# Wide attention: softmax sums packed into one square and spread after inversion, with a bank for the keys

**Profile.** The page is one execution under the profiler, slowest core; times in us unless marked ns, Lnnn a source line. Parts: engine busy times, 40 slices in busy tenths (PEclk is TensorE's granted clock), DMA queues, the critical chain, the costliest instruction groups (busy, mean ns, idle before and its releaser), DMA issues. The chain is left out here.

```text
span 2333.1 us, 42162 instructions
## 1 busy us (share of the span) xinstructions
PE 1950.4 (84%) x12511; PEld 992.0 (43%) x12666; DVE 1704.4 (73%) x3962; ACT 1054.4 (45%) x1981; POOL 642.1 (28%) x1132
## 2 busy tenths in 40 slices
PE   4887878868589888989898888749998989979996
PEld 2444444436334444535453444412333333237774
DVE  5777777757577777686878787678888888735666
ACT  1555555645144343333433343216666666634442
POOL 1222222226145444554545454410000000000000
PEclk8999999979699999999999999979999999989998
DMA  2000000030122221222222222000000000000000
GB/s 55 20 11 12 11 12 11 11 76 19 41 67 60 52 69 49 60 54 58 63 55 54 54 68 55 15 9 11 11 11 10 10 10 10 1 1 5 9 9 14
DMA packets 91745, 71.85 MB, mean 31 GB/s; under 512 B 22240, under 2 KB 89440, under 8 KB 91616
## 3 DMA queue, kind: packets, MB, share of 16 engines
q1 hardware_dynamic: 91616, 70.25, 12.3%
HBM read 8.60 MB, written 2.10 MB: 5 GB/s over the span
## 5 line engine op out<-in xcount | busy, mean ns | idle before, releaser
L1617 ACT ACTIVATE wide_probs<-banks 128x512 f32<-128x512 f32 (+1 forms) x384 | 201.3, 526 | 334.0 <-PE banks L1738 330.4
L499 ACT ACTIVATE last_probs<-banks 128x512 f32<-128x512 f32 x512 | 282.8, 596 | 150.2 <-PE banks L662 117.5
L372 DVE TENSOR_REDUCE last_neg_max<-banks 128x2 f32<-128x1024 f32 x256 | 309.5, 1222 | 52.8 <-PE banks L568 48.0
L1443 DVE TENSOR_REDUCE wide_neg_max<-banks 128x1 f32<-128x128 f32 (+3 forms) x512 | 229.7, 470 | 67.9 <-PE banks L1639 65.9
L499 ACT ACTIVATE first_probs<-banks 128x512 f32<-128x512 f32 (+1 forms) x384 | 190.8, 524 | 185.5 <-PE banks L662 184.8
L372 DVE TENSOR_REDUCE first_neg_max<-banks 128x2 f32<-128x256 f32 (+3 forms) x256 | 203.6, 821 | 67.9 <-PE banks L572 65.7
L1458 DVE RECIPROCAL wide_inverse<-banks 128x128 f32<-128x128 f32 x256 | 241.4, 946 | 9.7 <-PE banks L1662 9.4
L1738 PE MATMUL banks<-wide_q,wide_k 128*128 128x512 bf16 (+2 forms) x1016 | 203.4, 303 | 6.9 <-DMA wide_q<-wide_max_t 4.2
L1651 PE MATMUL banks<-wide_probs,wide_v 128*64 128x512 f32 (+3 forms) x1024 | 181.2, 454 | 3.2 <-POOL wide_probs L1418 3.2
L662 PE MATMUL banks<-last_q_alone,last_qkt 128*128 128x512 bf16 x483 | 165.8, 385 | 19.2 <-ACT last_probs L499 9.0
L1738 PEld LDWEIGHTS banks<-wide_q,wide_k 128*128 128x128 bf16 x1024 | 79.8, 98 | 202.1 <-ACT wide_probs L1617 95.3
(11 more groups left out here) (276 smaller groups left out, 3586.3 us busy)
## 6 DMA issues: line engine op xcount, KB each, us to landing
wide_q<-wide_part_high SPq DMA_DIRECT2D x128, 128.0 KB, 2.4
wide_k<-wide_part_high SPq DMA_DIRECT2D x256, 64.0 KB, 2.0
wide_q<-wide_part_low SPq DMA_DIRECT2D x128, 64.0 KB, 2.0
wide_k<-wide_part_low SPq DMA_DIRECT2D x128, 64.0 KB, 2.0
first_q_alone<-first_qkt SPq DMA_DIRECT2D x28, 128.0 KB, 2.5
last_q_alone<-last_qkt SPq DMA_DIRECT2D x28, 128.0 KB, 2.6
first_q_alone<-first_max_t SPq DMA_DIRECT2D x128, 2.0 KB
wide_q<-wide_max_t SPq DMA_DIRECT2D x128, 2.0 KB
```

Source lines behind the costliest of these rows:

```text
L372: nc.vector.tensor_reduce(s.neg_max[:, g, c, 2 * half:2 * half + 2], PS[:, bank:bank + 2, 0:keys], AX.X, ALU.max, negate=True).then_inc(s. ...
L499: nc.scalar.activation(s.probs[:, n % KEPT * GH + j, 0:width], PS[:, ST + j % 2, 0:width], ACT.Exp, scale=scale).then_inc(s.exp_done.sem, 1)
L1443: nc.vector.tensor_reduce(s.neg_max[:, p, c, a:a + 1], PS[:, n % 2, 0:P * (c + 1)], AX.X, ALU.max, negate=True).then_inc(s.row_max.sem, 1)
L1617: nc.scalar.activation(s.probs[:, sub, 0:width], PS[:, ST + i % 2, 0:width], ACT.Exp, scale=scale).then_inc(s.exp_done.sem, 1)
```

**Old kernel.**

| what | us |
|---|---|
| median of 3 runs | 2342.39 (2338.79 to 2342.66) |
| the profiled execution | 2334.81 |
| its span in the profile | 2333.1 |
| TensorE busy in the span | 1950.4 (84%) |
| VectorE busy in the span | 1704.4 (73%) |
| ScalarE busy in the span | 1054.4 (45%) |
| GpSimd busy in the span | 642.1 (28%) |

**Computes.**

```python
# x: (8, 512, 128); four stages, each x = x + _layernorm(stage(_layernorm(x)))
x = x + _layernorm(_L0_attn_ref(_layernorm(x, axis=-1), ...), axis=-1)   # 16 heads of 8, causal
x = x + _layernorm(_L0_ffn_ref(_layernorm(x, axis=-1), ...), axis=-1)
x = x + _layernorm(_L1_attn_ref(_layernorm(x, axis=-1), ...), axis=-1)   # the wide attention
x = x + _layernorm(_L1_ffn_ref(_layernorm(x, axis=-1), ...), axis=-1)    # narrow attention, 4 experts

def _L1_attn_ref(x, Wq, Wk, Wv, Wo, gamma, beta):   # 16 heads of 64, D = 128, S = 512
    q = jnp.einsum('bsd,hde->bhse', x, Wq)          # k, v likewise
    scores = jnp.einsum('bhse,bhte->bhst', q, k)
    causal = jnp.tril(jnp.ones((S, S), dtype=bool))
    scores = jnp.where(causal, scores / jnp.sqrt(jnp.float32(E)), -jnp.inf)
    attn = jax.nn.softmax(scores, axis=-1)
    out = jnp.einsum('bhst,bhte->bhse', attn, v)
    heads = out.transpose(0, 2, 1, 3).reshape(B, S, H * E)
    y = x + heads @ Wo
    mu = jnp.mean(y, axis=-1, keepdims=True)
    var = jnp.mean(jnp.square(y - mu), axis=-1, keepdims=True)
    return (y - mu) * jax.lax.rsqrt(var + LN_EPS) * gamma + beta
```

**Patch.** The exponentials' sums of a pair (2 heads x 512 queries) are no longer repeated on 128 partitions while they are summed. Products with a selector of 32 columns, which alternate between the two heads, put them into one 128x128 square, one quarter of the partitions for each tile of queries. One reciprocal inverts that square. Four products with further selectors spread the inverse over the 128 partitions of both heads, into the same bank of PSUM, and VectorE multiplies by it from there. Since one operand now comes from PSUM, ScalarE first copies the attention's products to SBUF, and they need one PSUM bank in place of two. The free bank goes to the key projection, which leaves the shared bank. GpSimd builds the selectors at the start of the stage.

```diff
@@ -1233,12 +1233,17 @@
         self.sums = sb("sums", [P, 2, 2, SEQ])
-        self.inverse = sb("inverse", [P, SEQ])
+        self.head_rows = sb("head_rows", [P, 2, QUAD])
+        self.spread_rows = sb("spread_rows", [P, TILES, P])
+        self.compact = sb("compact", [P, P])
+        self.raw = sb("raw", [P, 2, SEQ])
         self.y, self.y_norm = sb("y", [P, TILES, D]), sb("y_norm", [P, TILES, D])
-        self.cleared, self.ready = sig("cleared"), sig("ready")
+        self.cleared = sig("cleared")
         self.link = sig("link")
...
         self.stage_written, self.stage_read = sig("stage_written"), sig("stage_read")
+        self.keys_written, self.keys_read = sig("keys_written", PAIRS), sig("keys_read", PAIRS)
+        self.raw_kept = sig("raw_kept", PAIRS)
         self.xn_ready = sig("xn_ready")
...
@@ -1312,8 +1319,10 @@
 
-    ST, OUT, SUMS, STAGE = 2, 4, 6, 7
+    ST, OUT, KEYS, SUMS, STAGE = 2, 4, 5, 6, 7
+    SPREAD = 5
     FILLS = PAIRS * TILES * 2
+    first_banks = OUT, SUMS, SUMS
     out_t = core.X1[:, :, :].rearrange("p (a c) d -> p a (c d)", a=PAIRS)
...
@@ -1336,7 +1345,7 @@
                     sp.dma_start(s.q[other, 0, at, a, :], low).then_inc(s.placed[p].sem, 16)
-                stage.after(sp, f"k{p}")
+                sp.wait_ge(s.keys_read.sem, s.keys_read.at(t, p + 1))
                 for a in range(2):
...
@@ -1430,7 +1439,20 @@
                 s.norm2.power(nc, pool, BATCH - 1)
 
-            one_by_one(pool, lambda: s.norm.power(nc, pool, 0), turn, after)
+            def before():
+                s.norm.power(nc, pool, 0)
+                nc.gpsimd.memset(s.head_rows[:, :, :], 0.0)
+                nc.gpsimd.memset(s.spread_rows[:, :, :], 0.0).then_inc(s.selectors_ready.sem, 1)
+                pool.wait_ge(s.selectors_ready.sem, 1)
+                for a in range(2):
+                    nc.gpsimd.memset(s.head_rows[:, a, a::2], 1.0)
+                for c in range(TILES):
+                    rows = s.spread_rows[:, c, :].rearrange("p (a e) -> p a e", a=2)
+                    last = nc.gpsimd.affine_select(out=rows, in_=rows, compare_op=ALU.not_equal, fill=1.0,
+                                                   base=-QUAD * c, pattern=[[-1, 2], [0, HD64]], channel_multiplier=1)
+                last.then_inc(s.selectors_ready.sem, 1)
+
+            one_by_one(pool, before, turn, after)
 
         @block.vector
@@ -1448,29 +1470,27 @@
                                             s.max_parts[:, p, :, :, 0], ALU.subtract).then_inc(s.max_ready.sem, 1)
 
-            def invert(t, p, c):
-
-                first = isinstance(t, int) and t * PAIRS + p == 0
-                if c == 0:
-                    dve.wait_ge(s.sums_done.sem, s.sums_done.at(t, p + 1))
-                    if not first:
-                        dve.wait_ge(s.out_t_ready.sem, s.out_t_ready.at(t, p))
-                nc.vector.reciprocal(s.inverse[:, c * P:(c + 1) * P], PS[:, SUMS, c * P:(c + 1) * P]).then_inc(
-                    s.inverted.sem, 1)
+            def invert(t, p):
+
+                dve.wait_ge(s.sums_done.sem, s.sums_done.at(t, p + 1))
+                if not (isinstance(t, int) and t * PAIRS + p == 0):
+                    dve.wait_ge(s.spread_done.sem, s.spread_done.at(t, p))
+                nc.vector.reciprocal(s.compact[:, :], PS[:, SUMS, 0:P]).then_inc(s.inverted.sem, 1)
 
             def keep_products(t, p):
 
-                dve.wait_ge(s.inverted.sem, s.inverted.at(t, TILES * (p + 1)))
-                nc.vector.tensor_tensor(out_t[:, p, :], PS[:, OUT + p % 2, :], s.inverse[:, :], ALU.mult).then_inc(
+                dve.wait_ge(s.raw_kept.sem, s.raw_kept.at(t, p + 1))
+                dve.wait_ge(s.spread_done.sem, s.spread_done.at(t, p + 1))
+                nc.vector.tensor_tensor(out_t[:, p, :], s.raw[:, p % 2, :], PS[:, SUMS, :], ALU.mult).then_inc(
                     s.out_t_ready.sem, 1)
 
             def finish_pair(pair, sub, t, kind):
 
-                back, c = {3: (1, 0), 4: (1, 1), 5: (1, 2), 0: (2, 3), 1: (2, TILES)}.get(sub, (0, 0))
+                back = {3: 1, 1: 2}.get(sub, 0)
                 if back and (pair >= back or kind != "first"):
                     t_of, p = (t, pair - back) if pair >= back else (t - 1, pair - back + PAIRS)
-                    if c < TILES:
-                        invert(t_of, p, c)
+                    if back == 1:
+                        invert(t_of, p)
                     else:
                         keep_products(t_of, p)
@@ -1486,9 +1506,9 @@
                     dve.wait_ge(s.high_ready.sem, s.high_ready.at(t, n + 1))
-                    nc.vector.tensor_tensor(s.part_low[:, n % 2, p % 2, :], PS[:, stage.bank(name + str(p)), :],
-                                            s.part_high[:, n % 2, p % 2, :], ALU.subtract).then_inc(
-                                                s.stage_read.sem, 1)
+                    bank, read = (KEYS, s.keys_read) if name == "k" else (stage.bank(name + str(p)), s.stage_read)
+                    nc.vector.tensor_tensor(s.part_low[:, n % 2, p % 2, :], PS[:, bank, :],
+                                            s.part_high[:, n % 2, p % 2, :], ALU.subtract).then_inc(read.sem, 1)
                 elif name == "wo":
...
@@ -1568,12 +1586,17 @@
                     n = 2 * p + (name == "k")
-                    stage.drain(act, name + str(p))
+                    if name == "k":
+                        act.wait_ge(s.keys_written.sem, s.keys_written.at(t, p + 1))
+                        bank = KEYS
+                    else:
+                        stage.drain(act, name + str(p))
+                        bank = stage.bank(name + str(p))
                     if p >= 2:
...
                         act.wait_ge(s.placed[p - 2].sem, s.placed[p - 2].at(t, 0))
-                    nc.scalar.activation(s.part_high[:, n % 2, p % 2, :], PS[:, stage.bank(name + str(p)), :], ACT.Copy).then_inc(
+                    nc.scalar.activation(s.part_high[:, n % 2, p % 2, :], PS[:, bank, :], ACT.Copy).then_inc(
                         s.high_ready.sem, 1)
@@ -1586,10 +1609,19 @@
 
+            def keep_raw(t, p):
+
+                act.wait_ge(s.pv_done.sem, s.pv_done.at(t, nu * (p + 1)))
+                if p >= 2:
+                    act.wait_ge(s.out_t_ready.sem, s.out_t_ready.at(t, p - 1))
+                elif not (isinstance(t, int) and t == 0):
+                    act.wait_ge(s.out_t_ready.sem, s.out_t_ready.at(t, p - 1))
+                nc.scalar.activation(s.raw[:, p % 2, :], PS[:, OUT, :], ACT.Copy).then_inc(s.raw_kept.sem, 1)
+
             def keep_first_v(p):
...
                 act.wait_ge(s.first_v.sem, p + 1)
-                nc.scalar.activation(s.v[:, p, :, :, :].rearrange("p c a e -> p (c a e)"), PS[:, OUT + p, :],
+                nc.scalar.activation(s.v[:, p, :, :, :].rearrange("p c a e -> p (c a e)"), PS[:, first_banks[p], :],
                                      ACT.Copy).then_inc(s.first_v_kept.sem, 1)
...
@@ -1616,15 +1648,18 @@
                         nc.scalar.activation(s.probs[:, sub, 0:width], PS[:, ST + i % 2, 0:width], ACT.Exp,
                                              scale=scale).then_inc(s.exp_done.sem, 1)
+                        if sub == 2 and (pair or kind != "first"):
+                            keep_raw(t if pair else t - 1, (pair - 1) % PAIRS)
                         for name, ahead, p in s.beside(pair, sub, kind):
                             step(stage, name, t + ahead, p)
 
-            one_by_one(act, before, turn, lambda: None)
+            one_by_one(act, before, turn, lambda: keep_raw(BATCH - 1, PAIRS - 1))
 
         @block.tensor
...
             pe.wait_ge(core.constants_ready.sem, core.constants_ready.per_turn)
             pe.wait_ge(core.weights_c.sem, core.weights_c.per_turn)
+            pe.wait_ge(s.selectors_ready.sem, 2)
 
             def row_scores(t, n, first):
@@ -1644,11 +1679,11 @@
                 start = isinstance(t, int) and t == 0
                 pe.wait_ge(s.masked.sem, s.masked.at(t, n + 1))
-                if u == 0 and not (start and p < 2):
-                    pe.wait_ge(s.out_t_ready.sem, s.out_t_ready.at(t, p - 1))
+                if u == 0 and not (start and p == 0):
+                    pe.wait_ge(s.raw_kept.sem, s.raw_kept.at(t, p))
                 for i, (k, q0, at, width) in enumerate(units[u]):
                     for a in range(2):
-                        last = nc.tensor.matmul(PS[HD64 * a:HD64 * (a + 1), OUT + p % 2, q0:q0 + width],
+                        last = nc.tensor.matmul(PS[HD64 * a:HD64 * (a + 1), OUT, q0:q0 + width],
                                                 s.v[:, p % held, k, a, :], s.probs[:, u * 2 + a, at:at + width],
                                                 start=u == 0 and i == 0, stop=u == nu - 1 and i == len(units[u]) - 1)
@@ -1657,11 +1692,20 @@
                 pe.wait_ge(s.added.sem, s.added.at(t, 4 * (p + 1)))
```

(66 more changed lines are left out.)

**Outcome.** Run time stayed within half a per cent, up by 0.42%.

The changed kernel takes 2351.66 us, median of 6 runs (2346.06 to 2353.53), beside 2341.6 us for the kernel before (6 runs, 2338.79 to 2343.9): a ratio of 1.0042 with a 95% interval of 1.0029 to 1.0054. It is slower by 10 us, and the forecast was 20 us faster. The profiled execution took 2346.06 us, with a span of 2344.3 us. Every ratio here is to runs of the kernel before on the same chip; its median differs a little from one group of runs to the next.

What follows compares the result with a forecast made beforehand. The prediction took TensorE's own work to bound the wide attention: 80 us of waits gone, 58 us of TensorE work added and about 2 us of new waits, about 20 us faster in sum; 2322 us predicted, range 2298 to 2352.

Steps and rivals of the forecast that it cites:

- 80 us of waits gone: Wide attention, TensorE: 65.5 us ahead of the key projection plus 15 of 22.8 us ahead of the row scores.
- TensorE's own work sets the pace; the keys' bank takes the 65.5 us by itself: Wide attention: TensorE, busy 759 of 865 us, bounds it; the keys' own bank removes the 65.5 us key projection wait.
- About 2 us for new waits: Wide attention: about 2 us lost to the single product bank behind ScalarE's copy, spread behind inverse, and selectors at start.
- A net addition of 58 us on TensorE: Per pair, 64 times: spread adds 1.11 us, new sums 0.9 us, old sums' 1.10 us go; net 0.9 us.
- the strongest rival: New sums: quarters do not run side by side, adding 142 us, about 2396 us; chance of slower overall 0.16.
- 15 of the 22.8 us of waits for VectorE's row maxima come back: Ahead of the row scores: removing 192 reciprocals, 182 us of VectorE, returns 15 of TensorE's 22.8 us wait.

**Why the prediction was wrong.**

The sum of the prediction was 80 us of waits gone, 58 us of work added on TensorE and 2 us of new waits, so about 20 us faster; the kernel became 10 us slower.

**The main cause.** The change has two parts. The keys' own bank, with the products copied to SBUF, makes the kernel faster: alone it took 2320.45 us, ratio 0.993. The square with its selector products gives back more than that: with it the ratio is 1.0042, so it costs 0.0112, or 26 us on 2341. The largest piece of this is a term that the prediction's sum doesn't have, the length of TensorE's loop body. The square adds 40 TensorE instructions per pair, 320 per turn of the loop over sequences. In the timelines it lengthens the 64 pairs together by 24.0 us, and 17.1 us of that lie in the 14 pairs on either side of a change of sequence, where the loop turns, though these are only 14 of the 64 pairs.

That it is the length and not the work was tested by itself. Adding 40 other instructions per pair (20 products of one column, 0.57 us per pair) to the kernel with the keys' bank alone brought it from ratio 0.993 to 1.0044, as much as the square costs, and the packets of an instruction queue between 700 and 1400 us from 8 to 53 (54 in the changed kernel). One product of 512 columns instead, 0.91 us of work in 4 instructions, came to 0.9978 with 7 packets. The 36 more instructions thus cost at least the difference, 0.0066 or 15 us; in the timelines 14.4 us, 12.0 of them in those same 14 pairs. Of the square's 17.1 us there, the last 5 are not explained by this test.

The Trainium skill, "Runtime: NRT & Kernel Launch", section "Instruction fetch mechanics", says that TensorE's instruction memory holds 2048 instructions and is refilled in blocks of 16 KiB, 256 instructions, and that a taken branch to a target outside the current window of two blocks forces a fetch before execution goes on. The runs agree with the blocks (0.88 MB in 54 packets are 16 KB each) and with the fetch at the turn. They don't agree with a window of two blocks: the kernel before executes about 1180 recorded matmul and weight-load instructions per sequence, and its queue moved 8 packets in 700 us. Where the limit lies no run here shows.

**"TensorE's own work sets the pace; the keys' bank takes the 65.5 us by itself."** This step failed too, and it is why no gain was there to pay for the rest: the keys' bank brought 16 us. TensorE was busy for 88% of the stage (759 of 865 us), but in the plain pairs a second path was just as long: SyncE issues 12 transfers per pair back to back, the two with the row maxima last, and within the loop the next pair begins 1.73 us or more after the start of the last of them, 1.76 in most plain pairs. That makes 12.05 us per plain pair in the kernel before, in the changed one, and with the keys' bank alone. There the wait of 65.5 us went, and a wait of 47.8 us for the maxima's transfer came. Having ScalarE send the maxima, with no work removed, took this wait to 0.6 us, the plain pair to 10.84 us and the kernel from 2320.45 to 2273.31 us. The 4.2 us that the kernel before lost to this transfer looked like nothing, since the wait ahead of the key projection used up the same slack.

**"About 2 us for new waits."** It was 39.4 us for the sums' bank: the inverse is now multiplied straight out of PSUM, so TensorE can't write the next sums until VectorE is done, and VectorE did it just before TensorE came. With the multiplication one step earlier the wait was gone and the ratio fell from 1.0042 to 0.9986, 13 us. The rest of it turned into the wait for the maxima's transfer, 14.3 to 40.9 us.

**"A net addition of 58 us on TensorE."** This was nearly right, even pessimistic. The spread costs 75.1/64 = 1.17 us per pair (1.11 forecast), the sums 41.3/64 = 0.65 us (0.9 forecast, 1.10 before): 0.72 us net, 46 us in all. The four quarters of the partitions do run side by side; the strongest rival, that they do not, fell.

**"15 of the 22.8 us of waits for VectorE's row maxima come back."** VectorE's work in the stage fell from 656 to about 508 us, and this wait by 6.9 us, to 15.9. No run removes the reciprocals alone, so what they bring is not shown by itself. But with the multiplication a step earlier the 49 pairs away from the changes of sequence take 6.8 us less than with the keys' bank alone (662.1 against 668.9 us), though TensorE does 0.72 us more work in each. So there the square is no loss once the new wait is gone. It fits that over the stage the wait for VectorE's row maxima is 19.5 us in that kernel and 36.1 us with the keys' bank alone, but that this is the reason is not shown.

What stays open: which engine the second instruction queue (9 packets before, 34 in the changed kernel, 9 with the tiny products) feeds, and how much of the square's 26 us is owed to it; why SyncE's issues lengthen, which is seen only as happening together with the packets; and what the changed kernel would take with the maxima sent by ScalarE, which was not run.

**What to carry to other kernels.**

Before pricing a wait that a change removes, look at how long after the last transfer issue each round begins: if that distance is the same short one in round after round (1.76 us here), suspect that the round stands on the chain of issues, whatever share of its time the busiest engine works, and test it by sending one transfer from elsewhere. Small transfers that the next round waits for should not queue behind large ones that it doesn't need; sending them from another engine's queue brought 47 us here. And count the instructions of a loop body, not only their time: look at the packets of the instruction queues per turn, and compare the rounds beside the loop's turn with those in its middle.

**What the runs showed of the hardware that was not expected.**

- Eight fp32 products of 128 columns into four quarters of 32 partitions took 0.65 us per pair, 16 matmul instructions and as many weight loads; four fp32 products of 128 columns over all 128 partitions took 1.17 us.
- Twenty bf16 products of one column, each with its own weights of four columns, took 0.57 us, 29 ns each; 57 ns each had been expected.
- Forty instructions per pair that only wait on a semaphore long reached lengthened the plain pairs by about 3 us, far more than the forty of the tiny products. TensorE stood 2.6 us on average ahead of the key projection, 1.0 us before. In the 5.2 us behind one such stand, of 2.38 us, its granted clock was 0.67, in the 4.8 us up to there 1.00, so part of the 3 us is owed to the clock.
- Issues of transfers by SyncE took 1.0 to 2.4 us now and then in place of 0.6 us. Their number goes with the second instruction queue and not with the first: between 700 and 1400 us 30 and 31 such issues in the two kernels with the square (q14 34 packets, q8 54), 11 with the tiny products and 6 with the added waits (q14 9, q8 53 and 45), 2 in the kernel before (q14 9, q8 8).
